# Order of the first loads, the first fillers and the first block's steps, and the layout of weights and of the spilled residual, in an attention and mixture-of-experts kernel

### What does this kernel compute?

```python
def reference(...):                      # x is 2 x 1024 x 256 float32
    # layer 0 attention: one head of 256, causal
    n = layernorm(x) * gamma + beta
    q, k, v = n @ qkv[:, :256], n @ qkv[:, 256:512], n @ qkv[:, 512:]
    a = softmax(causal(q @ k.T / 16)) @ v @ o_proj + x
    x = layernorm(x + a)
    # layer 0 ffn: 16 heads of 128 with rope, then 4 experts, top 2
    h = layernorm(x) * ln1_w + ln1_b
    q, k, v = rope(h @ wq + bq), rope(h @ wk + bk), h @ wv + bv
    h = x + softmax(causal(q @ k.T / sqrt(128))) @ v @ wo + bo
    t = layernorm(h) * ln2_w + ln2_b
    w = softmax(top2(softmax(t @ w_gate)))
    m = sum_e w[e] * (gelu(t @ we1[e] + be1[e]) @ we2[e] + be2[e])
    return layernorm(x + h + m)
```

### What does the change do?

The first loads are issued by one engine in the order half of x, first pair of attention weights, other half of x, second pair. Fillers are one kind of float32 matmul over a zeroed tile (`nothing`), which is the first thing that GpSimd clears; nine of them stand in front and one in each later place, and the identity matrix is waited for only by the first real transpose. The first fold comes right behind the fillers. The high part of the first attention's normalised input (from its second half on) is made by ScalarE from the matmul result, and no longer copied by VectorE. The lists of steps of units 0 to 3 are put in another order on all engines. The weights wq and wk of a head come in one load, laid out by partition, as do wv and the experts' weights. The x1 rows that are kept in device memory are stored by partition, and read back by chunk of 512 tokens in place of by batch of 1024.

```diff
-        spill = nc.dram_tensor("x1_rows", (BATCH, T, D), F32).ap()
+        spill = nc.dram_tensor("x1_rows", (BATCH, NC, P, TC * D), F32).ap()
...
             def keep_busy(out, n):
                 for _ in range(n):
-                    pe.transpose(out[:, 0:P], ident[:, :], ident[:, :])
+                    pe.matmul(out[:, 0:P], nothing, nothing, start=True, stop=True)
             def warm(n):
-                keep_busy(ps_t[:, 0, :], 3)
+                keep_busy(ps_t[:, 0, :], 1)
             def first_warm():
-                pe.wait_ge(const_done, 3)
-                keep_busy(ps_t[:, 0, :], 20)
+                pe.wait_ge(nothing_done, 1)
+                keep_busy(ps_t[:, 0, :], 9)
             def half_transpose(g):
+                pe.wait_ge(const_done, 3)
...
             def start():                 # TensorE
                 first_warm()
                 warm(0)
+                fold_product(3)
                 warm(1)
                 warm(2)
-                fold_product(3)
                 warm(3)
                 half_transpose(0)
+                warm(4)
+                warm(5)
                 half_transpose(1)
                 fold_product(4)
                 project_half(0, 0)
+                project_half(0, 1)
                 project_half(1, 0)
-                project_half(0, 1)
                 project_half(1, 1)
                 project_v(0, 0)
                 project_v(0, 1)
+                ln_transpose(0, 1)
                 scores(0, 0)
-                ln_transpose(0, 1)
...
                     act.activation(x, ...)   # ScalarE: half_affine (if g) and ln_affine (if not job)
+                    act.activation(hT_hi[...], src, ACT.Identity, bias=..., scale=...)
...
-                    dve.tensor_copy(hT_hi[:, 0, k, cols], hf[:, k, :]).then_inc(...)   # VectorE
-                    dve.wait_ge(hT_hi_dve.sem, hT_hi_dve.at(0, c, k))
...
+            pool.memset(nothing, 0.0).then_inc(nothing_done, 1)
             pool.memset(ident[:, :], 0.0)
...
             def load_weights():          # ScalarE's queue
                 act.dma_start(vec[:, :], A["vectors"]).then_inc(vec_ld, 16)
-                act.dma_start(attn_st[:, 0:2, :], A["attn_w"][:, 0:2, :]).then_inc(w_attn_ld[0], 16)
...
             def start():                 # SyncE's queue
-                load_x(0, 0)
+                load_half(0)
+                load_first()
+                load_half(1)
                 load_rest()
                 load_x(0, 1)
...
             def load_qk_weights(p, h):
-                for j, name in enumerate(("wq", "wk")):
-                    sp.dma_start(wqk_st[:, j], A["L0_ffn_" + name][:, cols].rearrange("(k p) n -> p k n", p=P))...
+                sp.dma_start(wst[:, 0, :], A["head_qk"][2 * p + h])...
...
-            def load_x1(b):
-                for c in range(NC):
-                    sp.wait_ge(spilled[b, c], 16)
+            def load_x1(b, c):
+                sp.wait_ge(spilled[b, c], 16)
                 if b == 0:
                     sp.wait_ge(rope_done.sem, rope_done.at(LAST, 3))
                 else:
-                    sp.wait_ge(x1_added.sem, x1_added.at(0, 1))
-                sp.dma_start(x1_back, spill[b].rearrange("(t p) d -> p t d", p=P))...
+                    sp.wait_ge(x1_added.sem, x1_added.at(0, c))
+                sp.dma_start(flat(x1_back[:, tiles_of(c), :]), spill[b, c])...
```

More of the change, by code:

```diff
@@ L157, in build @@
         prob_b = sb("prob_b", [P, 2, T])
+        nothing = prob_b[:, 0, 0:P]
         out_st = prob_b[:, :, :].rearrange("p a (t d) -> p (a t) d", d=D)
@@ L253, in build @@
         spilled = {key: sem(f"spilled_{key[0]}{key[1]}") for key in chunks}
-        x1_ld = event("x1_ld", [(b,) for b in range(BATCH)], 16)
+        x1_ld = {key: sem(f"x1_ld_{key[0]}{key[1]}") for key in chunks}
         x1_added = event("x1_added", chunks)
@@ L707, in start @@
                 project_v(0, 1)
+                ln_transpose(0, 1)
                 scores(0, 0)
-                ln_transpose(0, 1)
                 scores(0, 1)
                 scores(0, 2)
+                scores(0, 3)
+                project_q(0, 2)
                 transposes(0, 0)
-                project_q(0, 2)
+                transposes(0, 1)
                 project_q(0, 3)
-                scores(0, 3)
-                transposes(0, 1)
                 project_v(0, 2)
+                transposes(0, 2)
                 scores(0, 4)
-                transposes(0, 2)
                 transposes(0, 3)
+                scores(0, 5)
                 first_outputs(0, 0, 0)
-                scores(0, 5)
                 project_v(0, 3)
@@ L734, in start @@
                 first_outputs(0, 1, 0)
+                project_v(1, 0)
                 project_q(1, 2)
                 scores(1, 0)
+                scores(1, 1)
+                scores(1, 2)
                 transposes(0, 7)
-                scores(1, 1)
-                project_v(1, 0)
                 project_q(1, 3)
-                scores(1, 2)
+                first_outputs(0, 1, 1)
                 transposes(1, 0)
-                first_outputs(0, 1, 1)
                 scores(1, 3)
+                transposes(1, 1)
                 project_v(1, 1)
                 project_v(1, 2)
-                transposes(1, 1)
                 scores(1, 4)
@@ L767, in start @@
                 first_outputs(1, 1, 0)
+                scores(2, 0)
                 transposes(1, 7)
-                scores(2, 0)
                 scores(2, 1)
                 project_q(2, 3)
+                project_v(2, 2)
                 scores(2, 2)
+                transposes(2, 0)
                 scores(2, 3)
-                transposes(2, 0)
-                project_v(2, 2)
                 first_outputs(1, 1, 1)
                 project_q(3, 0)
+                transposes(2, 1)
+                transposes(2, 2)
                 scores(2, 4)
-                transposes(2, 1)
                 project_v(2, 3)
-                transposes(2, 2)
                 transposes(2, 3)
+                scores(2, 5)
                 project_q(3, 1)
-                scores(2, 5)
                 outputs(2, 0)
@@ L990, in half_affine @@
                         act.wait_ge(ln_mm.sem, ln_mm.at(0, 0, k))
+                    if g:
+                        act.activation(hT_hi[:, 0, k, cols], ps_s[:, KD * g + k, 0:CH // 2], ACT.Identity,
+                                       bias=ln_b[:, 0, k:k + 1], scale=ln_w[:, 0, k:k + 1])
                     ins = act.activation(hf[:, k, cols], ps_s[:, KD * g + k, 0:CH // 2], ACT.Identity,
@@ L1009, in ln_affine @@
                     src = m_bank("ln", job, c, k) if job else ps_s[:, KD * c + k, :]
+                    if not job:
+                        act.activation(hT_hi[:, b, k, c * CH:(c + 1) * CH], src, ACT.Identity, bias=ln_b[:, m, k:k + 1],
+                                       scale=ln_w[:, m, k:k + 1])
                     act.activation(hf[:, k, :], src, ACT.Identity, bias=ln_b[:, m, k:k + 1],
@@ L1183, in start @@
                 ln_affine(0, 1)
+                double(0, 0)
                 exponent(0, 0)
+                exponent(0, 1)
+                high_first(0, 2)
+                exponent(0, 2)
                 high_p(0, 0)
-                high_first(0, 2)
-                double(0, 0)
-                exponent(0, 1)
+                high_p(0, 1)
                 high_first(0, 3)
-                high_p(0, 1)
-                exponent(0, 2)
-                high_values(0, 2)
                 exponent(0, 3)
                 high_p(0, 2)
+                high_qk_weights(0, 0)
+                high_values(0, 2)
                 high_p(0, 3)
@@ L1201, in start @@
                 ln_affine(1, 0)
+                double(1, 0)
+                ln_affine(1, 1)
                 high_p(0, 5)
-                ln_affine(1, 1)
                 exponent(0, 6)
@@ L1209, in start @@
                 high_first(1, 2)
+                high_values(1, 0)
+                exponent(1, 0)
                 high_p(0, 7)
[L1211 to L1215, removed]
                 high_first(1, 3)
-                high_p(1, 0)
+                ln_rows(2, 0)
                 exponent(1, 1)
                 exponent(1, 2)
-                ln_rows(2, 0)
+                high_p(1, 0)
+                high_p(1, 1)
                 high_values(1, 1)
+                exponent(1, 3)
                 high_values(1, 2)
-                high_p(1, 1)
-                exponent(1, 3)
                 exponent(1, 4)
@@ L1233, in start @@
                 high_values(1, 3)
+                add_bias(2, 0)
                 high_v_weights(0)
@@ L1236, in start @@
                 ln_affine(2, 1)
-                exponent(1, 6)
                 add_bias(2, 1)
                 add_bias(2, 2)
+                exponent(1, 6)
                 high_p(1, 5)
-                high_qk_weights(0, 1)
+                high_values(2, 0)
                 high_qk(2, 0)
```

(113 more changed lines are left out.)

64 lines of the change are left out of this document (21 added, 43 removed).

### What did one profiled run look like?

One profiled execution on the slowest core, in us unless ns is written; L12 is line 12 of the kernel. 1 busy time (PEld: TensorE's weight loads), 2 busy tenths in 40 slices (PEclk: granted clock), 3 DMA queues, 4 the chain that ended last, 5 costly groups with the idle time before them and its releaser, 6 DMA issues.

```text
span 1119.9 us, 20439 instructions
## 1 busy us (share of the span) xinstructions
PE 1106.1 (99%) x7134; PEld 1011.8 (90%) x7134; DVE 831.7 (74%) x1982; ACT 741.3 (66%) x1573; POOL 639.5 (57%) x514
## 2 busy tenths in 40 slices
PE   8999999999999999999999999999999999999997
PEld 8999899999999999999999999999999999888996
DVE  7876877777777777777777777777777777885677
ACT  4666866666666666666666666666666666777664
POOL 2216756555555555556555555565555555877665
PEclk9999999999999999999999999999999999999999
DMA  5002312121212121212121212121212112222001
GB/s 175 1 1 81 108 40 53 39 62 39 52 39 62 38 53 38 62 38 52 38 59 37 51 38 62 39 52 39 62 39 52 38 44 57 58 76 67 1 20 57
DMA packets 44774, 56.55 MB, mean 50 GB/s; under 512 B 6016, under 2 KB 26624, under 8 KB 44672
## 3 DMA queue, kind: packets, MB, share of 16 engines
q1 hardware_dynamic: 44384, 54.68, 19.5%
q10 hardware_dynamic: 288, 0.56, 0.2%
HBM read 17.47 MB, written 4.19 MB: 19 GB/s over the span
## 4 chain that ended last, share of the span: by engine, by line
PE 93%; POOL 3%; DVE 2%; issue 2%; ACT 1%; POOLq 0%; ACTq 0%; DVEq 0%
PE ps_m L440 56%; PE ps_s L440 23%; PE ps_t L589 11%; PE ps_m L486 1%; POOL work L2221 1%; POOL work L2225 1%; POOL qk_lo L2232 1%; PE ps_t L446 0%; DVE acc L1738 0%; PE ps_m L647 0%; DVE ps_s L1698 0%; DVE pT_lo L1705 0%; DVE rows L1631 0%; PE ps_m L461 0%; POOL qk_lo L2279 0%
## 5 line engine op out<-in xcount | busy, mean ns | idle before, releaser
L2221 POOL TENSOR_TENSOR work<-work,rope 128x512 f32<-128x512 f32 x128 | 166.7, 1302 | 227.9 <-DMA work<-work 227.9
L1705 DVE TENSOR_TENSOR pT_lo<-ps_t,pT_hi 128x512 fp32r<-128x512 f32 (+3 forms) x408 | 210.7, 551 | 27.9 <-ACT pT_hi L1125 25.8
L1125 ACT ACTIVATE pT_hi<-ps_t 128x512 fp32r<-128x512 f32 (+3 forms) x408 | 182.8, 489 | 67.6 <-PE ps_t L589 67.2
L1698 DVE CUSTOM_DVE_ANT_0 ps_s<-ps_s,causal 128x128 f32<-128x128 f32 (+7 forms) x272 | 203.6, 767 | 4.5 <-PE ps_s L440 2.1
L2225 POOL TENSOR_TENSOR work<-work 128x512 f32<-128x512 f32 x128 | 167.4, 1308 | 10.1
L2232 POOL TENSOR_TENSOR qk_lo<-work,qk_hi 128x512 fp32r<-128x512 f32 x128 | 162.9, 1293 | 14.8 <-ACT qk_hi L1082 14.7
L1738 DVE SCALAR_TENSOR_TENSOR acc<-ps_m,rinv,acc 128x256 f32<-128x256 f32 x272 | 118.8, 478 | 60.8 <-PE ps_m L440 60.8
L1076 ACT ACTIVATE work<-ps_m,bqk 128x512 f32<-128x512 f32 x128 | 88.8, 694 | 112.8 <-PE ps_m L440 112.8
L1118 ACT ACTIVATE prob_b<-ps_s,nmax 128x640 f32<-128x640 f32 (+3 forms) x136 | 130.3, 958 | 19.7 <-DVE nmax L1698 16.6
L440 PE MATMUL ps_s<-qk_hi 128*128 128x384 f32 (+5 forms) x384 | 140.6, 366 | 1.2 <-POOL qk_lo L2232 1.2
L1659 DVE SCALAR_TENSOR_TENSOR work<-ps_m,bqk,rope 128x512 f32<-128x512 f32 x128 | 95.5, 746 | 52.3 <-ACT work L1076 52.0
(11 more groups left out here) (214 smaller groups left out, 2819.1 us busy)
## 6 DMA issues: line engine op xcount, KB each, us to landing
work<-work SPq DMA_DIRECT2D x256, 128.0 KB, 2.3
acc<-in_x_tiles SPq DMA_DIRECT2D x8, 256.0 KB, 6.3
wst<-in_L_ffn_wq SPq DMA_DIRECT2D x16, 128.0 KB, 2.5
wst<-in_L_ffn_wk SPq DMA_DIRECT2D x16, 128.0 KB, 2.4
wo_st<-in_L_ffn_wo SPq DMA_DIRECT2D x16, 128.0 KB, 2.1
wst<-in_L_ffn_wv SPq DMA_DIRECT2D x8, 256.0 KB, 3.0
x_rows<-acc SPq DMA_DIRECT2D x4, 512.0 KB, 3.4
wst<-in_L_ffn_we SPq DMA_DIRECT2D x8, 256.0 KB, 2.8
```

The lines of the kernel that those rows point to most:

```text
L1125: act.activation(pT_hi[:, slots, cols], t_bank(u, i, j)[:, 0:size * P].rearrange("p (j q) -> p j q", q=P), ACT.Copy).then_inc(t_hi.sem, t_ ...
L1698: dve.tensor_tensor_reduce(s, s, causal[:, T - (i + 1) * P:T], -1.0, ABOVE_ALL, ALU.add, ALU.min, accum_out=nmax[:, u % 2, i:i + 1]).then_ ...
L1705: dve.tensor_tensor(pT_lo[:, slots, cols], t_bank(u, i, j)[:, 0:size * P].rearrange("p (j q) -> p j q", q=P), pT_hi[:, slots, cols].bitcas ...
L2221: pool.tensor_tensor(qs[:, x % 2, :], qs[:, x % 2, :], sin_t[:, c * CH:(c + 1) * CH], ALU.mult).then_inc(sin_done.sem, sin_done.up(u, x))
```

### How fast was the old version?

| what | value |
|---|---|
| median of 3 runs | 1121.68 us (1120.64 to 1122.01) |
| the profiled execution's own time | 1121.74 us |
| its span | 1119.9 us |
| TensorE busy | 1106.1 us, 99% of the span |
| VectorE busy | 831.7 us, 74% |
| ScalarE busy | 741.3 us, 66% |
| GpSimd busy | 639.5 us, 57% |
| TensorE busy in the first 8 us | 4.39 us |
| TensorE busy from 14 to 40 us | 25.91 of 26.00 us |
| TensorE busy from 100 to 125 us | 23.32 of 25.00 us |
| TensorE busy from 1110 to 1120 us | 2.97 of 10.00 us |

### What did the forecast say?

TensorE, busy for 99% of the span, was taken to bound the kernel, so only idle or filler time at the ends and its few waits could be won. Sum: 1.9 + 1.4 = 3.3 us, so 1118.4 us, range 1115.3 to 1121.2.

### Faster or slower?

The kernel needs nearly the same time, 0.21% less.

| | kernel before | changed kernel |
|---|---|---|
| median, 21 runs each | 1122.42 us (1120.64 to 1124.08) | 1119.80 us (1119.20 to 1121.34) |
| ratio of after to before, 95% interval | | 0.9979 (0.9973 to 0.9985) |
| the profiled execution's own time | 1121.74 us | 1120.56 us |
| its span | 1119.9 us | 1118.7 us |
| TensorE busy in the first 14 us | 10.39 us | 12.65 us |

The ratio is 2.4 us less (1.7 to 3.0 of 1122 us).

The account below looks back on a forecast made before the run.

Parts of the forecast that it names:

- The start: Up to the second fold: first fold hides in the wait for the rows of x, second ends near 11.4 us; 1.9 us less.
- The waits: First units: the new order can take back TensorE waits of 1.2, 0.5 and 0.5 us; 1.4 of 2.2 us counted.
- The layouts and the tail: Loads by partition and x1 read by chunks are off the path; nothing counted for them, nor for the tail.
- The way to the other side: Units 0 to 2: new order starves TensorE, three new waits of about 1.2 us take back the whole gain, for 1122 us.

### Why was the prediction right in sign and too large in size?

The change made the kernel faster by 2.4 us of 1122 (ratio 0.9979, 0.9973 to 0.9985); a second comparison, on other rounds, gave 1.7 us (0.9985, 0.9977 to 0.9994). The forecast was 3.3 us less, 1118.4 us, and 1119.8 was measured. 0.7 us of that distance isn't the change's: three runs of the kernel before had a median of 1121.68 us, and 21 runs have 1122.42. The greatest chance was given to a gain of over 0.2%; 0.21% was measured, and 0.15% the second time, so that it came out on that side is in part luck.

**What brings the gain.** Two things, both TensorE time that was idle or filled: the first fold of the attention weights is done while the rows of x are still awaited, and the new order of the first units' steps takes away a wait of 1.2 us near 114 us (TensorE's, for `qk_lo`, the low part of a query/key tile). The whole change without its layouts took 1119.25 us, and the whole change beside it 1119.29 us, so no part of it shows as coming from the loads by partition or the read-back by chunks; the layouts alone had the ratio 1.0000 (0.9991 to 1.0009). That start and order together make the gain is shown by these times; how it is divided between them is read from traces. The lead of a kernel, below, is how much earlier the same VectorE step starts than in the trace of the kernel before.

**The start, forecast as 1.9 us.** The reasoning was that the first weights land at about 5.8 us, the first fold hides in the wait for the rows of x, and these rows then set the pace. They landed at 5.94 us, the fold ran from 5.98 us, and the second half of x came at 6.67 us as against 6.64. With the start alone changed the lead was 1.2 us from 33 us on. The rows did set the pace: in the five profiles with the new start the last tile's rows were ready 0.05 to 0.06 us before its transposes began, and the second fold ended 5.28 us after the second half of x came, which was at 6.67 to 7.21 us (the weights came 0.7 us ahead of it in all five). But both ends of the subtraction were off (and they are 1.8 us apart, not 1.9). The second fold was to end near 11.4 us; it ended at 11.95, because the last tile's rows were ready only at 9.6 us and the last four transposes ran until 10.22, where an end at 11.4 asks for 9.7. And the 13.2 us taken for the kernel before was the lowest value of its start. Five profiled kernels here have the old start, and their 29 fillers took 4.97, 6.16, 6.21, 5.42 and 5.95 us; the second fold ended at 13.24, 14.43, 14.48, 13.60 and 14.22 us, 14.0 in the mean, each 4.66 us after the end of its fillers. The five profiles of the new start have 11.95, 12.04, 12.49, 12.05 and 12.22 us, 12.15 in the mean. So the mean gain is 1.8 us: the forecast's size came out by luck, by two errors that cancel.

The fillers differ because TensorE begins at the lower clock, 1.2 GHz, and it rises sooner or later. A filler takes 109 ns once it has risen (three in 0.33 us behind the fold), and the 29 took 171 to 214 ns each. The windows give the granted clock as 1.00 in all of that stretch, but the traces have no record of it so early: in the kernel before the first one starts at 6.94 us, and from there on its fillers follow each other every 0.11 us, where it was 0.22. In the kernel whose fillers took 6.21 us the first record is at 9.47 us. The Trainium skill, page "TensorE: Matmul & The Clock Gate", section "What's actually happening", says that the number of matmuls before the rise varies from run to run of one kernel. The traces agree: 1.2 us between the shortest and the longest run of the same 29 fillers. The old start puts all of them ahead of the first fold, so their duration counts in full. The new start has ten fillers there (nine, and the one of the next place), which end before the weights come, so their duration no longer counts; what varied in its place is when the loads came. Whether the times vary less by it isn't shown: 21 runs each had a range of 2.1 us with the change and 3.4 without, but 21 later runs of the kernel before had 2.2 us, and 11 of the changed kernel beside them 2.5.

**The waits, forecast as 1.4 of 2.2 us: this is the term that was too large.** The wait of 1.2 us for qk_lo went, and both waits of 0.5 us stayed. The lead grew between 54 and 127 us by 0.9 and 1.0 us in the two profiles of the changed kernel, and by 1.0 us with the new order of steps alone. The forecast counted a share of all three waits, and only one of them went. Nothing can be counted for a wait only because the order around it is new: each needs its own reason. The reason for the one that went is on GpSimd. It stood idle for 4.6 us waiting for the swap of unit 2's fourth tile (two copies by SyncE's queue that exchange the tile's halves for the rotation), with the third tile's low part (1.3 us) queued behind that tile. In the changed kernel that low part stands ahead, and the rotation of the fourth tile follows it at 107.28 us without a wait. In the kernel before, moving only that low part and its high part ahead left 0.8 us of the wait and won nothing in time (ratio 1.0004), as ScalarE's high part of the fourth tile, 0.74 us until GpSimd went on, had been hidden behind it, and 0.6 us was lost to a longer wait earlier. With the 512 KB store of x1 also issued later the wait was gone from the trace and the lead grew by 1.1 us; the swap then took 3.9 us from issue to use, and 4.3 us with the store beside it. In all, six profiles with the store there have 4.1 to 4.3 us, and five with it later, the changed kernel's among them, 3.5 to 3.9 us.

**The layouts and the tail, forecast as nothing.** Nothing was seen of either; for the layouts the timed intervals leave room for up to 1.0 us either way. From the end of TensorE's last step before its waits at the tail to the end of the span it is 12.9 us before (1107.00 to 1119.9) and 12.9 after (1105.79 to 1118.7). The new layout has fewer packets, 33,286 where there were 44,774. For the old, shorter ones the Trainium skill, page "DMA: Bandwidth & Descriptors", section "Specifications", names 512 bytes as the least size for full rate, and a weight row of 128 float32 is just that long. The rows don't speak against it, though they don't test it: a head's weights took 2.4 and 2.5 us in two loads of 128 KB before, and 2.9 us in one of 256 KB after; the 256 KB of wv took 3.0 us in either layout.

**The way to the other side.** A second pass of ScalarE over the normalised tiles was to starve TensorE. No wait for ScalarE shows in the changed kernel among those of TensorE; the largest waits that it has behind the start are the old ones of 0.5 us.

**What stays open.** By the traces the parts are 1.8 us and 0.9 to 1.0 us, 2.8 in all. The two timed comparisons say 1.7 to 3.0 and 0.7 to 2.6 us, so the sum is at the upper end of one and beyond the other. The parts alone are too small for 11 runs each: the start gave 0.7 us less (from 1.7 less to 0.3 more, so the 1.8 of the traces lies just outside), the order 0.3 us less (from 1.3 less to 0.7 more). With the new start but the first loads in their old order and queue the time was 0.2 us more (from 0.8 less to 1.2 more): in its one profile the first fold came late and at the lower clock (3.78 us), so how much of the start's gain the order of the loads carries isn't known. The run with the two steps and the later store won its 1.1 us in the one profiled execution, and its timed interval, 0.7 us less to 1.3 more, leaves that out; so those three moves aren't shown to be what the whole order does. Why GpSimd's wait for an earlier swap varied between 0.72 and 1.59 us, in kernels that have the same steps up to there, wasn't found.

The profiled execution of the changed kernel was only 1.2 us shorter. That isn't a part given back in every execution: the lead was 2.6 us at 982 us, and then TensorE's granted clock fell to 0.50 (1.2 GHz) from 986 to 988 us, and cost 1.4 us. A second profile of the same kernel had the clock at 1.00 there and kept its lead, 2.1 us to the end. Whether the change makes the fall more frequent isn't known.

### What carries over to other kernels?

Where TensorE is busy for 99% of the span, look at what its busy time is made of: 8 us of fillers and idle time at the start held 1.8 us, by the traces, that real work (a fold whose inputs came early) could fill. Before a low part or any hidden step is moved ahead of a wait, ask what has been hiding behind it: moving a step of 1.3 us gave 0.5 us in the trace, and no gain was seen in the time, as ScalarE's 0.74 us came into view. And before a gain of 1 us is read off two profiles of a kernel of 1120 us, compare a few executions with the same start: here it varied by 1.2 us, and a single fall of the clock took 1.4 us.

### What did the runs show of the hardware that was not expected?

- 29 float32 transposes of 128x128 that began at 3.61 us took 4.97 to 6.21 us in different executions. They came every 0.22 us at first and every 0.11 us later, and in the kernel before, the trace's first record of the granted clock (1.00) starts at that change, at 6.94 us, when TensorE had run nothing but such transposes.
- After ten fillers and an idle time of 1.15 us a float32 product of eight records ran at the lower clock, in 3.78 us against 1.89. With nearly the same idle time, 1.11 us, another execution had it in 1.99 us.
- At 985 to 990 us six of the eleven profiles taken (kernel before included) have a wait of TensorE of 0.33 us. In three of these six the granted clock then was 0.50 for a few us, and in the other three and in the five without the wait it stayed at 1.00. The two profiles of the changed kernel had equal waits there, and one fell.
- A swap (two copies of 128 KB within on-chip memory) with a 512 KB store issued 0.6 us behind it took 4.1 to 4.3 us from issue to use in six profiles, and 3.5 to 3.9 us in five where the store came 10 us later.
